# A graph layer's gather ring cut from eight macros to four, a second wait for GpSimd, and a later place for one early macro's projection

**Trace summary.** The page is one execution under the profiler, slowest core; times in us unless marked ns, Lnnn a source line. Parts: engine busy times, 40 slices in busy tenths (PEclk is TensorE's granted clock), DMA queues, the critical chain, the costliest instruction groups (busy, mean ns, idle before and its releaser), DMA issues.

```text
span 798.8 us, 11661 instructions
## 1 busy us (share of the span) xinstructions
PE 583.4 (73%) x3564; PEld 509.9 (64%) x3617; DVE 552.0 (69%) x1897; ACT 345.3 (43%) x482; POOL 566.8 (71%) x634
## 2 busy tenths in 40 slices
PE   6956679587783696778558867796787878678772
PEld 6845668476673586668456766675666767567651
DVE  5975997667974465799557489986766556367464
ACT  7944534233330543334173633163336544716422
POOL 6057777777777777777777777777777777777740
PEclk9997989696887798969869988699899999999877
DMA  7977453435223333432344422225432433342331
GB/s 261 313 241 184 138 163 92 105 82 121 53 52 106 101 82 75 85 88 55 96 130 130 106 72 59 59 78 152 120 90 83 140 106 78 119 122 55 102 65 53
DMA packets 52596, 88.10 MB, mean 110 GB/s; under 512 B 11253, under 2 KB 28894, under 8 KB 52527
## 3 DMA queue, kind: packets, MB, share of 16 engines
q0 software_dynamic: 18768, 38.75, 20.5%
q1 hardware_dynamic: 33509, 48.40, 19.1%
q10 hardware_dynamic: 250, 0.13, 0.1%
HBM read 71.48 MB, written 15.75 MB: 109 GB/s over the span
## 4 chain that ended last, share of the span: by engine, by line
POOL 49%; issue 18%; DVE 14%; DMA 11%; PE 3%; ACT 3%; DVEq 0%; SPq 0%; POOLq 0%
POOL gathered L672 49%; DMA gathered<-proj_rows,src_tab 6%; DMA dist_bc<-tile_dist 2%; DVE member L1363 2%; DVE near_ids L1205 2%; DMA thirds<-slot_tables 2%; DVE near_dist L1204 1%; DVE message L1372 1%; DVE agg L1388 1%; DVE ps_prepare L1201 1%; DMA slot_tables<-pairs,address_i 1%; PE ps_sum L952 1%; DMA near_dist<-in_edge_weight 1%; DVE short_move L1203 1%; DVE move L1203 1%
## 5 line engine op out<-in xcount | busy, mean ns | idle before, releaser
L672 POOL DMA_INDIRECT gathered<-proj_rows,src_tab x552 | 534.7, 969 | 168.2 <-issue 164.6
L952 PE MATMUL ps_sum<-member,message 128*128 128x64 f32 x1120 | 163.9, 295 | 106.1 <-DVE agg L1388 105.9
L952 PEld LDWEIGHTS ps_sum<-member,message 128*128 128x128 f32 x1120 | 154.2, 213 | 117.4 <-issue 58.7
L1372 DVE TENSOR_TENSOR message<-ps_w,gathered 128x512 f32<-128x512 f32 x140 | 96.3, 688 | 183.2 <-DMA gathered<-proj_rows,src_tab 99.8
L777 ACT ACTIVATE act_t<-ps_h 128x512 f32<-128x512 f32 x140 | 81.9, 595 | 252.5 <-PE ps_h L931 252.0
L940 PEld LDWEIGHTS ps_w<-fw_sb,act_t 128*128 128x128 f32 x1120 | 162.5, 209 | 25.6 <-issue 13.3
L940 PE MATMUL ps_w<-fw_sb,act_t 128*128 128x128 f32 x1120 | 161.0, 291 | 20.0 <-ACT act_t L777 16.3
L931 PE MATMUL ps_h<-rbf,fw_halves 128*128 128x256 f32 x560 | 172.6, 436 | 0.8 <-ACT rbf L772 0.8
L1363 DVE TENSOR_SCALAR member<-iota_f,dst_tab,cut_tab 128x64 f32<-128x64 f32 x560 | 160.0, 329 | 0.2 <-DVE counts L1188 0.2
L931 PEld LDWEIGHTS ps_h<-rbf,fw_halves 128*128 128x128 f32 x560 | 107.9, 214 | 11.2 <-ACT rbf L772 1.1
L1388 DVE TENSOR_TENSOR agg<-agg,ps_sum 128x64 f32 x368 | 79.7, 217 | 12.8 <-PE ps_sum L952 11.5
(11 more groups left out here) (180 smaller groups left out, 533.3 us busy)
## 6 DMA issues: line engine op xcount, KB each, us to landing
dist_bc<-tile_dist SPq DMA_DIRECT2D x66, 204.0 KB
gathered<-proj_rows,src_tab POOLq DMA_INDIRECT x552
x_ring<-in_x SPq DMA_DIRECT2D x24, 256.0 KB, 5.1
proj_rows<-x_ring SPq DMA_DIRECT2D x24, 256.0 KB, 4.4
x_ring<-in_x SPq DMA_DIRECT2D x24, 250.0 KB
out_nodes<-x_ring SPq DMA_DIRECT2D x22, 250.0 KB
thirds<-slot_tables SPq DMA_DIRECT2D x4, 384.0 KB, 3.8
slot_tables<-emptied SPq DMA_DIRECT2D x3, 436.0 KB, 5.4
```

The source lines that it names most:

```text
L672: nc.gpsimd.indirect_dma_start(out=gathered[:, slot, :], out_offset=None, in_=rows, in_offset=bass.IndirectOffsetOnAxis(ap=table[:, c:c + ...
L952: last = nc.tensor.matmul(ps_sum[:, at:at + WINDOW], message[:, m % 2, t * P:(t + 1) * P], member[:, m % 2, t, :], start=(t % n == 0), sto ...
L1372: V.tensor_tensor(message[:, n % 2, :], ps_w[n % 2][:, :], gathered[:, MACRO * slot:MACRO * (slot + 1), :].rearrange("p t f -> p (t f)"), ...
```

**Starting point.**

- time, median of 3 runs: 801.38 us (801.18 to 802.03)
- the profiled execution: 800.99 us, its span 798.8 us
- GpSimd busy: 566.8 us (71%)
- VectorE busy: 552.0 us (69%)
- TensorE matmuls busy: 583.4 us (73%)
- ScalarE busy: 345.3 us (43%)
- chain that ended last: GpSimd 49%, issue 18%, VectorE 14%, DMA 11%, TensorE 3%, ScalarE 3%
- gathers (L672), 552 of the 560 in the records: 534.7 us busy, 969 ns each
- mean granted TensorE clock: 0.873

**Task.**

```python
rbf = exp(-(distances[:, None] - centers) ** 2 / (2 * width * width))      # 50 centers
cut = 0.5 * (cos(pi * distances / CUTOFF) + 1) * (distances <= CUTOFF)
W = (silu(rbf @ fw1 + fb1) @ fw2 + fb2) * cut[:, None]
messages = (x[src] @ pw + pb) * W
agg = segment_sum(messages, dst, num_segments=12500)
out = layernorm(x + x + (silu(agg @ mw1 + mb1) @ mw2 + mb2))
```

**Patch.** The ring of gathered macros has four places in place of eight, so GpSimd waits for the message of macro m-4. From macro 4 on it also waits until TensorE has made the second layer of macro m-2. The transposes and the projection of the second early macro move: TensorE makes the transposes behind the second layer of macro 0, directly ahead of the projection, and ScalarE copies the turned rows behind the first silu; before, both macros' rows were turned ahead of everything else of the macros. The `gathered` tensor keeps its size.

```diff
-SLOT_MACROS = 8
+SLOT_MACROS = 4
 GATHERED_TILES = max(SLOT_MACROS * MACRO, 2 * UNIT)
@@ gpsimd
                 if m >= SLOT_MACROS:
                     pool.wait_ge(main.msg_ready, m - SLOT_MACROS + 1)
+                if m >= SLOT_MACROS:
+
+                    pool.wait_ge(main.w_ready, m - 1)
                 for t in range(MACRO):
                     gather_tile(src_tab[k % 2], c + t, MACRO * (m % SLOT_MACROS) + t,
                                 main.gathered[m % SLOT_MACROS], x if m < EARLY else proj)
@@ scalar
-            for m in range(EARLY):
-                early_turned_rows(m)
+            early_turned_rows(0)
             act.wait_ge(lanes_ready, 1)
             radial(main, 0, 0, 32)
             early_rows(0)
@@
                 silu(main, m, m % 2)
                 if m + 1 < EARLY:
+                    early_turned_rows(m + 1)
                     early_rows(m + 1)
                 nodes(m)
@@ tensor
             turn_rows(main, 0, GROUP_SIZES[0])
-            for m in range(EARLY):
-                early_turn(m)
+            early_turn(0)
             pe.wait_ge(weights_loaded, 16 * 8)
@@
                 second_layer(main, m, m)
                 if m + 1 < EARLY:
+                    early_turn(m + 1)
                     early_project(m + 1)
                 if m >= 1:
                     sum_tiles(m - 1)
```

**Predicted.** The prediction took GpSimd's gathers to bound the kernel and summed stops of 8 + 4.7 + 4.0 + 2.3 = 19 us, all at the end. It forecast 820 us, range 809 to 829, with a 0.93 chance of slower.

**Outcome.** Run time went up by 4.9%.

| | before | after |
|---|---|---|
| time, median | 802.46 us (10 runs, 800.28 to 805.34) | 841.53 us (9 runs, 837.71 to 847.57) |
| profiled execution, its span | 800.99 us, 798.8 us | 846.0 us, 843.8 us |
| first gather begins | 51.84 us | 50.71 us |
| last gather begins | 768.93 us | 814.01 us |
| GpSimd busy | 566.8 us | 567.0 us |

The changed kernel takes 1.0488 times as long, with a 95% interval of 1.0458 to 1.0518: 39 us more. The span of the profiled execution is longer by 45.0 us, and the last gather begins 45.1 us later. That execution took 846.0 us, 4.5 us more than the median, so the 45 us of its trace stand for the 39 us of the medians. GpSimd's busy time and the 969 ns of a gather are as before, so all of the difference is idle time between gathers.

A forecast was written before the change was run, and what follows sets the result against it.

The forecast's parts named there:

- the term for the last group: Preparing of the last group: it lags less than the earlier ones, estimated at 2 to 3 us, 2.3 in the sum.
- the stretches put at nothing: Steady stretches: second layer of two macros back is done some 5 us ahead, so the wait costs nothing.
- the start: Gathers of macro 4 wait for macro 2's second layer, 11.2 us later; moved projection saves 3 us, leaving 8 us.
- the second lag: Preparing of a later group: macro 69's first gather at 406.07 us, macro 67's second layer ending at 410.04, costing 4.0 us.
- GpSimd bounds the kernel, and what it loses is not won back: Gathers, first to last: GpSimd issues without a pause, so all 19 us of stops appear at the end.
- The lags in the preparing of later groups: GpSimd's waits at macro 40 (4.7 us), macro 69 (4.0 us) and in the last group (2 to 3 us).
- In the steady stretches the wait costs nothing: Between group preparations: second layer of two macros back is done some 5 us ahead, so no time is lost.
- The other side: Earlier first silu pulls work forward, lags shrink, gathers run evener: about 799 us; chances 0.03 faster, 0.04 same.
- three places and an estimate: Basis of the 19 us: start 8, macro 40 4.7, macro 69 4.0, and an estimated 2.3 for the last group.

**Why the time rose by 39 us, twice what the prediction gave.**

The main cause: GpSimd issues the gathers of all 140 macros one after the other, at about 5.0 us a macro, and was the engine that set the end. The change makes it wait for TensorE's second layer of the macro two behind. With that wait alone added the kernel took 842.63 us against 800.34 (1.0488, 1.0443 to 1.0534); with the whole change the ratio is 1.0488 as well (1.0458 to 1.0518); with the change but without that wait it took 804.36 us (1.0043). In the profiled execution (846.0 us, 4.5 us above the median) the stops of GpSimd add up to 46.0 us, and its last gather begins 45.1 us later.

The prediction gave 19 us: 8 at the start, 4.7, 4.0 and 2.3 in the preparing of three later groups, and nothing elsewhere. It had the cause right. What failed are sizes: the term for the last group first of all, then the stretches put at nothing, the start, and the second lag. Below, a lag is the time from GpSimd being ready for a macro to the end of the second layer of two macros back.

- **GpSimd bounds the kernel, and what it loses is not won back: right.** Its stops are 46.0 us, its gathers began 1.1 us sooner, and the span of the same execution is 45.0 us longer. The Trainium skill, in Perfetto Trace Analysis, section Optimization Strategy, says to look for the gaps on the engine that is contended and to find the semaphore that ends each. The trace agrees with that way of working, as the list of gaps gives the whole difference.

- **The start, put at 8 us: the mechanism was right, the size was not.** The stop ahead of macro 4 is 11.7 us over the usual 0.30. The earlier projection was to bring the second layer of macro 2 forward by 3 us of a lag of 11.2. That layer ended at 82.91 us instead of 83.85, but GpSimd came free 0.7 us sooner as well, so the lag shrank by 0.3 us only, and a restart of 0.75 us came on top. The trace shows three things in the way: ScalarE's first squares, which the move set free, then stood 4.28 us for the transfer of their distances; the transposes, the copy and the projection now stand ahead of the second silu, which began at 74.77 us instead of 76.52, 1.75 us sooner and not 3; and the matmuls of macro 2's second layer took 1.86 us instead of 1.05, as the mean granted clock over them was 0.51 (the level of 1.2 GHz) instead of 1.00 (2.4 GHz). With the early order alone the kernel took 800.6 us against 800.34.

- **The lags in the preparing of later groups, put at 4.7, 4.0 and 2.3 us: all too small, the last by far.** The 4.7 us were read from the second gather of macro 40; from its first, the lag in the trace of before is 6.0 us, and the stop is 5.7 us. The 4.0 us were taken for macro 69 and belong to the second gather of macro 68, whose lag is 5.2 us; the stops ahead of macros 68 and 69 are 6.1 and 1.3 us. The last group, put at 2 to 3 us by estimate, has 5.8 us ahead of macro 90, 6.0 ahead of 100, and 1.2 and 0.7 ahead of 103 and 104, in all 13.8 us. In the trace of before the layer already lagged there, by 4.9 us at macro 90 and 3.7 us at macro 104. This is the largest single miss, 11.5 us.

- **"In the steady stretches the wait costs nothing": wrong.** Ahead of macros 20 and 21 stand 1.3 and 2.4 us, ahead of 59 2.6 us and ahead of 28 1.0 us: 7.3 us. In the trace of before the layer of two macros back was late by 1.0, 1.3 and 2.2 us at macros 20, 21 and 59. From macro 110 on it was 1.6 to 8.6 us ahead, and there the changed kernel has no stop.

- **The restart was left out.** At nine of the ten long stops GpSimd begins 0.74 to 0.76 us after the second layer's last matmul ends (1.17 at macro 90). The sum stood in the trace of before: with every macro's second layer set beside the gathers of two macros later, the largest lag of each of the seven stretches taken and 0.75 us added, it is 12.0, 2.0, 6.8, 2.9, 6.0, 5.7 and 4.5 us, about 40 us, beside the 39 us measured. The 19 us rested on three places and an estimate for the rest.

- **The other side, that fewer gathers in flight would run evener and the lags shrink: nothing of it.** A gather took 969 ns before and after.

The ring of four was not the cause, though the view of waits puts 46.8 us down to VectorE's message. With ring and early order in and the wait for the second layer out, the stops were 3.4 us in all. With the wait in and the ring at eight the view still named the message for 25.9 us.

Why the second layer lags where it does is read from the trace and was not tried. Ahead of the stops at macros 20, 40, 68 and 100 ScalarE stands 13.62, 15.93, 15.84 and 5.33 us for distances (`dist_bc`), and the silus of macros 18, 38, 66 and 98 come behind that. At macros 40 and 68 these are distances of the group in work, which was packed long before. They come late because SyncE issues their transfers, in the order of its program, behind the load of the next group's rows (`thirds`), and that load waits for a scatter by GpSimd (L667):

```profile
258.56 1.01 POOL L667 DMA_INDIRECT slot_tables<-pairs,address_i  x1 [0.30 <-issue]
261.20 0.38 SPq L486 DMA_DIRECT2D thirds<-slot_tables  x1
261.68 0.81 SPq L508 DMA_DIRECT2D dist_bc<-tile_dist  x2
```

The squares for macros 40 to 43 then begin at 272.13 us. Ahead of the stop at macro 90 TensorE waits 4.4 us for VectorE's sums and then makes a node matmul of 1.88 us ahead of the second layer. These lags were there before as well (17.30 us for macro 40's distances); the ring of eight and the absence of the wait let GpSimd run on over them. TensorE's mean granted clock was 0.849 in the profiled execution after and 0.873 before; how much of the 39 us came by way of slower matmuls was not separated.

One other account of the restarts falls by the trace. The Trainium skill, in SBUF — State Buffer, section SBUF: two separate sides, says that some VectorE instructions hold a port that GpSimd shares, and that GpSimd then waits for the whole instruction. Most restarts come just behind the multiply of VectorE, which looks like it. But ahead of macro 59 the gather begins in the middle of a copy, and ahead of macro 69 in the middle of the multiply itself (440.91 to 441.60 us), each 0.74 to 0.76 us after the second layer as elsewhere; both instructions have one operand in PSUM and one in SBUF:

```profile
379.11 1.92 PE L943 MATMUL ps_w<-fw_sb,act_t 128*128 128x128 f32 x8
...
381.31 0.82 DVE L1206 COPY_PREDICATED move<-ps_prepare,move 128x596 int32<-128x596 int32 x1
381.77 0.95 POOL L672 DMA_INDIRECT gathered<-proj_rows,src_tab  x1 [2.91 <-PE ps_w L943]
...
439.61 1.05 PE L943 MATMUL ps_w<-fw_sb,act_t 128*128 128x128 f32 x8
...
440.91 0.69 DVE L1375 TENSOR_TENSOR message<-ps_w,gathered 128x512 f32<-128x512 f32 x1 [0.66 <-PE ps_w L943]
...
441.42 0.95 POOL L672 DMA_INDIRECT gathered<-proj_rows,src_tab  x1 [1.58 <-PE ps_w L943]
```

**What to carry to other kernels.**

An engine that is never idle and sets the end must not be tied closely to engines that lag now and then: the slack between them has to cover the largest lag, not the mean one. Here a distance of two macros cost 39 us, three macros 9 us, and the ring of four with no such wait 4 us. To price such a wait, set the event waited for beside the waiting engine's own time for every step of the loop, take the largest excess of each stretch, add the restart, and add these up: that gives about 40 us here, where three places and an estimate gave 19. And when a wait has several semaphores, or its event also releases a short instruction elsewhere, the releaser that a profile names can be the bystander: check that the named one was the macro that the program waits for.

**What was not expected of the hardware.**

A wait long met cost GpSimd nothing that shows (0.30 us between gathers with and without it), while one that stopped it cost 0.74 to 0.76 us from the end of the releasing matmul to the start of the gather, in the changed kernel and in the runs beside it. Two long stops are outside: 1.17 us at macro 90 of the changed kernel, and 0.28 us at macro 4 with the wait alone, where the gather's own record is 1.51 us long instead of 0.95. VectorE's multiply, where it stood ready for the same matmul, began 0.03 to 0.05 us after it (macros 4, 21, 40, 68 and 100).

At macro 28 GpSimd stood 1.28 us although macro 26's second layer had ended at 211.02 us, 1.0 us before GpSimd came free. The same shows with the wait alone (1.72 us), and not in the kernel before. What held it is not shown:

```profile
209.19 1.83 PE L943 MATMUL ps_w<-fw_sb,act_t 128*128 128x128 f32 x8
...
211.07 0.95 POOL L672 DMA_INDIRECT gathered<-proj_rows,src_tab  x1 [0.30 <-PE ps_w L943]
...
213.30 0.95 POOL L672 DMA_INDIRECT gathered<-proj_rows,src_tab  x1 [1.28 <-issue]
```
